# First stage: hidden activations transposed by DMA, with a longer lag between the steps of a tile

### What is the reference?

```python
x = x + _L0_gnn_ref(_layernorm(x, axis=-1), adj, ...)

def _L0_gnn_ref(x, adjacency, epsilon, W1, b1, rms_weight, W2, b2):
    neighbor_sum = jnp.einsum('bnm,bmd->bnd', adjacency, x)
    agg = epsilon * x + neighbor_sum
    h = jnp.einsum('bnd,dh->bnh', agg, W1) + b1        # 128 -> 512
    h = jax.nn.silu(_rmsnorm(h, rms_weight))           # over the 512
    out = jnp.einsum('bnh,hd->bnd', h, W2) + b2        # 512 -> 128
    return out
```

### What does the change do?

The halves of the hidden values are now taken before the transpose: ScalarE copies `A_H` to the high half and VectorE subtracts, both in the untransposed layout in SBUF (`A_HALVES`, two buffers of 128 x 1,024 fp16, 256 KB each). A DMA on SyncE's queue, with `transpose=True`, turns each into `A_TURNED` (four buffers, one per tile of a group). TensorE's four fp32 transposes a tile are gone. The first product may use four PSUM banks (2 to 5) instead of two, VectorE normalises two tiles behind the first product instead of one, the halves are made three behind, and the second product comes six behind instead of three. Some instructions change their place in each engine's list, and the adjacency transposes of a group are made a group earlier.

```diff
@@ -217,6 +217,7 @@
 
         a2 = Carve(WORK[:, 0:WORK_A])
         A_XN = [a2.take(PER, D) for _ in range(2)]
+        A_TURNED = [a2.take(2 * CH, P, dt=F16) for _ in range(PER)]
         A_XH = [a2.take(PER, D, dt=F16) for _ in range(2)]
         A_XL = [a2.take(PER, D, dt=F16) for _ in range(2)]
         A_GH = [a2.take(WIDE, dt=F16) for _ in range(2)]
@@ -233,8 +234,7 @@
         hidden_at = a2.at
 
         A_H = [a2.take(HID) for _ in range(4)]
-        A_HH = [a2.take(CH, P, dt=F16) for _ in range(2)]
-        A_HL = [a2.take(CH, P, dt=F16) for _ in range(2)]
+        A_HALVES = [a2.take(2, HID, dt=F16) for _ in range(2)]
         A_JUNK = [a2.take(HID, dt=F16) for _ in range(2)]
 
         rows = Carve(WORK[:, hidden_at:])
@@ -343,6 +343,7 @@
         piece_scaled, piece_lo = sem("piece_scaled"), sem("piece_lo_ready")
 
         load = [sem("load_even"), sem("load_odd")]
+        turned = [sem(f"A_turned_{t}") for t in range(PER)]
         store = [sem("store_even"), sem("store_odd")]
 
 
@@ -352,7 +353,7 @@
             "adjT", "adj_hi", "adj_lo",
             "agg", "agg_hi", "agg_lo",
             "h", "sq", "seps", "rs", "norm",
-            "silu", "hT", "hT_hi", "hT_lo",
+            "silu", "h_hi", "h_lo",
             "y", "x1")}
         B = {k: sem("B_" + k) for k in (
             "mv", "veps", "rstd", "nb", "xn", "xT", "xT_hi", "xT_lo",
@@ -449,7 +450,24 @@
                     sp.dma_start(S_EXP[:, L1_PIECE:, FF + c * D:FF + (c + 1) * D],
                                  ew2_in.rearrange("e (c p) d -> c p e d", p=P)[c]).then_inc(w_experts_l1, 16)
 
-            over_groups(sp, a_load, 4, 0)
+            def a_turn(g, t):
+                n = g.tile(t)
+                sp.wait_ge(A["h_lo"], n + 1)
+                reached(sp, A["y"], n - 3)
+                sp.dma_start(A_TURNED[t], A_HALVES[t % 2].rearrange("p a b -> p (a b)"), transpose=True).then_inc(turned[t], 16)
+
+            def a_body(g):
+                for t in range(PER):
+                    g3, t3 = behind(g, t, 3)
+                    if g3.live():
+                        a_turn(g3, t3)
+                    if t == 1 and g.plus(3).live():
+                        a_load(g.plus(3))
+
+            for n in range(3):
+                a_load(Group(0, n))
+            for n in range(GROUPS + 1):
+                a_body(Group(0, n))
 
             sp.wait_ge(zeroed, 1)
             spare = BLOCKS - TILES
@@ -588,11 +606,12 @@
 
             def a_body(g):
                 for t in range(PER):
+                    if t == 0 and g.plus(1).live():
+                        a_xlo(g.plus(1))
                     if g.live():
                         n = g.tile(t)
                         power(A_RS[t % 2], A_SE[t % 2], A["seps"], n + 1, A["rs"], 1)
                     if t == 0 and g.plus(1).live():
-                        a_xlo(g.plus(1))
                         a_offd(g.plus(1))
                     if t == 2 and g.plus(2).live():
                         a_rstd(g.plus(2))
@@ -733,33 +752,34 @@
 
             def a_body(g):
                 for t in range(PER):
+                    g2, t2 = behind(g, t, 2)
+                    g3, t3 = behind(g, t, 3)
+                    if g3.live():
+                        n = g3.tile(t3)
+                        act.wait_ge(A["silu"], n + 1)
+                        past, tp = behind(g3, t3, 2)
+                        reached(act, turned[tp], past.n * 16 + 16)
+                        nc.scalar.activation(A_HALVES[t3 % 2][:, 0], A_H[t3], ACT.Copy).then_inc(A["h_hi"], 1)
+                    if g2.live():
+                        n = g2.tile(t2)
+                        act.wait_ge(A["norm"], n + 1)
+                        nc.scalar.activation(A_H[t2], A_H[t2], ACT.Silu).then_inc(A["silu"], 1)
+                    if t == 0 and g.plus(1).live():
+                        xn_hi(g.plus(1))
                     if g.live():
                         n = g.tile(t)
                         act.wait_ge(A["h"], n + 1)
                         reached(act, A["rs"], n - 1)
                         reached(act, A["sq"], n - 1)
 
-                        nc.scalar.activation(A_JUNK[t % 2], PS[:, 2 + t % 2, :], ACT.Square, scale=UNSCALE * HID ** -0.5,
+                        nc.scalar.activation(A_JUNK[t % 2], PS[:, 2 + t, :], ACT.Square, scale=UNSCALE * HID ** -0.5,
                                              accum_out=A_SS[t % 2]).then_inc(A["sq"], 1)
-                    if t == 0 and g.plus(1).live():
-                        adj_hi(g.plus(1))
-                    g1, t1 = behind(g, t, 1)
-                    g2, t2 = behind(g, t, 2)
-                    if g2.live():
-                        n = g2.tile(t2)
-                        act.wait_ge(A["hT"], n + 1)
-                        reached(act, A["y"], n - 1)
-                        nc.scalar.activation(A_HH[t2 % 2], PS[:, 4 + t2 % 2, :].rearrange("p (a b) -> p a b", b=P), ACT.Copy).then_inc(A["hT_hi"], 1)
-                    if t == 0 and g.plus(1).live():
-                        xn_hi(g.plus(1))
+                    if t == 3 and g.plus(2).live():
+                        adj_hi(g.plus(2))
+                    if t == 2 and g.plus(1).live():
+                        agg_hi(g.plus(1))
                     if t == 1 and g.plus(-1).live():
                         piece(g.plus(-1))
-                    if g1.live():
-                        n = g1.tile(t1)
-                        act.wait_ge(A["norm"], n + 1)
-                        nc.scalar.activation(A_H[t1], A_H[t1], ACT.Silu).then_inc(A["silu"], 1)
-                    if t == 2 and g.plus(1).live():
-                        agg_hi(g.plus(1))
                 if isinstance(g.n, int) and g.n == GROUPS - 1:
                     late_hi()
 
@@ -767,6 +787,7 @@
             xn_hi(Group(0, 0))
             near_hi()
             agg_hi(Group(0, 0))
+            adj_hi(Group(0, 1))
             over_groups(act, a_body, 2, 1)
 
 
@@ -1032,34 +1053,33 @@
             def a_body(g):
                 up = g.plus(1)
                 for t in range(PER):
-                    g1, t1 = behind(g, t, 1)
                     g2, t2 = behind(g, t, 2)
+                    g3, t3 = behind(g, t, 3)
                     if t == 0 and up.live():
                         a_xn(up)
-                    if g1.live():
-                        n = g1.tile(t1)
+                    if g2.live():
+                        n = g2.tile(t2)
                         dve.wait_ge(A["rs"], n + 1)
-                        reached(dve, A["hT"], n - 3)
-                        nc.vector.scalar_tensor_tensor(A_H[t1], PS[:, 2 + t1 % 2, :], A_RS[t1 % 2][:, 0:1], RMSW[:],
+                        reached(dve, A["h_lo"], n - 3)
+                        nc.vector.scalar_tensor_tensor(A_H[t2], PS[:, 2 + t2, :], A_RS[t2 % 2][:, 0:1], RMSW[:],
                                                        ALU.mult, ALU.mult).then_inc(A["norm"], 1)
+                    if g3.live():
+                        n = g3.tile(t3)
+                        dve.wait_ge(A["h_hi"], n + 1)
+                        nc.vector.tensor_tensor(A_HALVES[t3 % 2][:, 1], A_H[t3], A_HALVES[t3 % 2][:, 0], ALU.subtract).then_inc(A["h_lo"], 1)
+                    if t == 0 and up.live():
+                        a_adjlo(up)
+                    if t == 1 and up.live():
+                        a_deg(up)
                     if t == 2 and g.plus(2).live():
                         a_stats(g.plus(2))
+                    if t == 3 and up.live():
+                        a_agglo(up)
                     if g.live():
                         dve.wait_ge(A["sq"], g.tile(t) + 1)
                         nc.vector.tensor_scalar(A_SE[t % 2], A_SS[t % 2], RMS_EPS, None, ALU.add).then_inc(A["seps"], 1)
-                    if t == 3 and up.live():
-                        a_agglo(up)
-                    if t == 1 and up.live():
-                        a_adjlo(up)
-                    if g2.live():
-                        n = g2.tile(t2)
-                        dve.wait_ge(A["hT_hi"], n + 1)
-                        reached(dve, A["y"], n - 1)
-                        nc.vector.tensor_tensor(A_HL[t2 % 2], PS[:, 4 + t2 % 2, :].rearrange("p (a b) -> p a b", b=P), A_HH[t2 % 2], ALU.subtract).then_inc(A["hT_lo"], 1)
-                    if t == 1 and up.live():
-                        a_deg(up)
-                    if t == 3 and g.plus(-1).live():
-                        a_out(g.plus(-1))
+                    if t == 3 and g.plus(-2).live():
+                        a_out(g.plus(-2))
                     if isinstance(g.n, int) and g.n == GROUPS and t == 0:
                         dve.wait_ge(A["agg"], GROUPS)
                         dve.wait_ge(A["x1"], 1)
@@ -1088,7 +1108,7 @@
             near_lo()
             a_stats(g0.plus(1))
             a_agglo(g0)
-            over_groups(dve, a_body, 2, 1)
+            over_groups(dve, a_body, 2, 2)
 
 
             def b_stats(g):
```

(38 more changed lines are left out.)

### What does the profiler show before the change?

How to read it: one execution, slowest core, us unless ns; L and a number is a source line. 1 busy time by engine, 2 the same in 40 slices (tenths; PEclk the granted TensorE clock), 3 DMA queues, 4 the chain that set the end, 5 groups by cost and what they waited for, 6 DMA issues and landing times. The chain is left out here.

```text
span 872.8 us, 24394 instructions
## 1 busy us (share of the span) xinstructions
PE 727.8 (83%) x7911; PEld 506.4 (58%) x7911; DVE 569.3 (65%) x1894; ACT 558.9 (64%) x1156; POOL 382.4 (44%) x408
## 2 busy tenths in 40 slices
PE   2999999999589999559999953899985699999982
PEld 1566666666323333136666631677765598888882
DVE  4688888887625554555555525899975467777762
ACT  2677777777567777257777723577654467777771
POOL 4565665565205666700000018778710024444444
PEclk9999999999689999779999985555555699999997
DMA  3911110100000111236666731111100577777771
GB/s 90 235 40 36 36 30 24 36 18 2 24 1 26 40 37 40 76 119 222 229 237 231 269 113 44 39 34 34 38 1 0 214 257 279 274 270 264 268 264 37
DMA packets 99703, 98.86 MB, mean 113 GB/s; under 512 B 18444, under 2 KB 71604, under 8 KB 99640
## 3 DMA queue, kind: packets, MB, share of 16 engines
q1 hardware_dynamic: 94576, 88.89, 30.4%
q0 software_dynamic: 4096, 8.40, 3.1%
q10 hardware_dynamic: 968, 0.79, 0.3%
HBM read 20.71 MB, written 14.16 MB: 40 GB/s over the span
## 5 line engine op out<-in xcount | busy, mean ns | idle before, releaser
L564 POOL TENSOR_TENSOR WORK<-WORK,NEGH 128x4 f32<-128x4 f32 (+1 forms) x144 | 116.1, 810 | 207.7 <-DVE WORK L989 131.3
L638 POOL DMA_INDIRECT WORK<-rows_out,POS x64 | 63.6, 994 | 165.9 <-DMA rows_out<-XN 148.4
L1220 DVE TENSOR_TENSOR XN<-XN 128x512 f16<-128x512 f32 x72 | 49.9, 692 | 54.8 <-ACT XN L838 54.8
L1432 PE MATMUL PS<-WORK,XN 128*128 128x128 f16 (+1 forms) x544 | 80.2, 210 | 0.0
L1433 PE MATMUL PS<-WORK,XN 128*128 128x128 f16 (+1 forms) x544 | 79.6, 208 | 0.0
L1434 PE MATMUL PS<-WORK,XN 128*128 128x128 f16 (+1 forms) x544 | 79.4, 207 | 0.0
L742 ACT ACTIVATE WORK<-PS 128x512 f16<-128x512 f32 x64 | 38.2, 597 | 51.7 <-PE PS L1434 51.2
L776 ACT ACTIVATE WORK<-X,WORK 128x128 f32<-128x128 f32 x128 | 52.6, 489 | 29.0 <-DVE WORK L1005 29.0
L622 POOL DMA_INDIRECT rows_in<-XN,POS x64 | 62.4, 975 | 18.7 <-issue 17.7
L924 ACT ACTIVATE PS<-PS 128x512 f32<-128x512 f32 x64 | 37.6, 588 | 49.6 <-PE PS L1434 49.5
L835 ACT ACTIVATE XN<-PS,FB 128x512 f32<-128x512 f32 x72 | 48.8, 678 | 29.5 <-PE PS L1434 29.5
(11 more groups left out here) (306 smaller groups left out, 2636.8 us busy)
## 6 DMA issues: line engine op xcount, KB each, us to landing
WORK<-WEXP SPq DMA_DIRECT2D x72, 288.0 KB, 2.5
XN<-WEXP SPq DMA_DIRECT2D x64, 256.0 KB, 2.4
WORK<-WEXP SPq DMA_DIRECT2D x32, 256.0 KB, 2.4
XN<-rows_in SPq DMA_DIRECT2D x72, 64.0 KB, 1.8
rows_out<-XN SPq DMA_DIRECT2D x18, 256.0 KB, 2.9
X<-x SPq DMA_DIRECT2D x16, 256.0 KB, 2.7
WEXP<-WEXP SPq DMA_DIRECT2D x16, 256.0 KB, 2.3
SLOT<-WEXP SPq DMA_DIRECT2D x16, 256.0 KB, 2.3
```

The costliest lines, as they stand in the source:

```text
L564: nc.gpsimd.tensor_tensor(dst, src, NEGH[:, 0:k], ALU.pow).then_inc(s_out, 1)
L638: nc.gpsimd.indirect_dma_start(out=C_Y[g.parity][:, t], out_offset=None, in_=ROWS_OUT[:, :], in_offset=bass.IndirectOffsetOnAxis(ap=POS[:, ...
L1220: nc.vector.tensor_tensor(S_HL[q.parity][:, c], S_H[:, c], S_HH[q.parity][:, c], ALU.subtract).then_inc(S["h_lo"], 1)
L1432: nc.tensor.matmul(dst, lhs[0], rhs[0], start=start, stop=False)
```

### What were the times without the change?

| | before |
|---|---|
| time, median of 3 runs | 870.82 us |
| the profiled execution: its time / its span | 874.57 / 872.8 us |
| PE busy | 727.8 us (83%) |
| DVE busy | 569.3 us (65%) |
| ACT busy | 558.9 us (64%) |
| POOL busy | 382.4 us (44%) |
| DMA moved | 98.86 MB, mean 113 GB/s |

### What happened to the run time?

The edit cost 1.3% of the run time.

The changed kernel takes 882.91 us (median of 4 runs, 881.17 to 884.54), against 871.91 us for the kernel before, run beside it: ratio 1.0131, 95% interval 1.0088 to 1.0174. It is slower by 11 us. The forecast was 857 us.

A forecast was written before the change was run, and what follows sets the result against it. The prediction took TensorE to bound the first stage before the change and VectorE after it. Its terms summed as 871 - 21 (shorter groups) + 4 (late start) + 3 (longer end) = 857 us, range 838 to 895.

The forecast's parts named there:

- TensorE bounds the stage, and four transposes give back 0.53 us a tile: First stage: TensorE, busy 38.32 of 40 us, binds; removing its transposes frees 2.1 us a group, leaving about 9.8.
- VectorE then binds with 10.6 us of work, 11.1 with imperfect joints: minus 21 us: First stage: VectorE becomes the bound; a group falls from 12.48 to 11.1 us, 1.4 less in each of 15 groups.
- The subtraction keeps its size when it reads SBUF instead of PSUM: First stage, VectorE: its subtraction was assumed to take as long from SBUF, within 10.6 us of work a group.
- The first transposes stand behind the weights: plus 4 us: Start of the first stage: transposing transfers queue on SyncE behind three weight transfers of 7.6 to 8.4 us; first tiles wait.
- Six tiles of lag lengthen the end: plus 3 us: End of the first stage: the second product, six tiles behind, lengthens it by 3 us.
- The transposing transfer was the open term, and 6 us of it the way to a slower kernel: First stage: transfer time unknown, break-even 4.9 us; at 6 us a tile needs 3.65, total 905 us; chance of slower 0.27.
- The danger that was named: First stage: with two buffers of halves, copy, subtraction and a 6 us transfer pace each tile, adding 0.53 us in 64.

### Why was the prediction wrong?

The forecast was 857 us, and the change took 882.9, against 871.9 before. **The main cause: in its first stage the changed kernel does not turn TensorE's freed time into shorter groups, because VectorE waits about 2 us a group in a ring of in-order instruction lists; a group takes 12.67 us where it took 12.50. With that gain missing, a late start and a longer end make the kernel slower.** With the square moved between the high half and SiLU and the row sum moved one step later, and every transpose still done by DMA, a group takes 11.62 us and the kernel 872.3; with the last layer's expert weights also loaded earlier it takes 864.5.

The forecast was 14 us less than before; the two profiled executions show 10 us more. The middle of the stage accounts for most of the difference: the forecast took 21 us from it, and from the fourth group's first product to the last tile's it gave 0.5. The start lost 8.6 us instead of 4 and the end 8.1 instead of 3, and the later stages, which were to stay as they are, were 6.2 us shorter.

- *TensorE bounds the stage, and four transposes give back 0.53 us a tile.* Right as far as it goes. After the change TensorE waits at the group's boundary (1.36 us for VectorE's low half of the aggregate). That it can even fall to 1.2 GHz there, for about 7 us in three of ten groups, was not forecast, but it costs the group nothing: one with that stretch took 12.91 us and one at full clock throughout 12.90.
- *VectorE then binds with 10.6 us of work, 11.1 with imperfect joints: minus 21 us.* This is the step that failed. The work is right: 33.58 / 40 x 12.67 = 10.6 us. The joints are 2 us, not 0.5. VectorE waits 1.3 us a group for GpSimd's mask of the adjacency, which stands behind an operation that waits for ScalarE, and 0.6 us for ScalarE's square, which stands behind a SiLU that waits for VectorE's normalising. Adding up busy time and taking the largest engine left out what the new order does. No single move was enough: with VectorE's row sum one step later alone the kernel took 898.1 us, with ScalarE's square between high half and SiLU alone 887.3 (VectorE's wait for the mask grew from 1.3 to 1.8 us a group), with the two together 872.3.
- *The subtraction keeps its size when it reads SBUF instead of PSUM.* Right alone (683 ns in the change, 687 before), wrong in company. In the changed kernel it is GpSimd that pays: its subtraction of expert weights, begun 0.01 us behind VectorE's, takes 1,690 ns instead of 1,159, and its mask 1,468 instead of 1,272. With the row sum moved alone VectorE pays for the overlap with the expert weights, 1.46 us instead of 0.68. This is why a wait that is taken away comes back in part. The Trainium skill, "SBUF — State Buffer", section "SBUF: two separate sides", says that a VectorE operation with two SBUF inputs and a GpSimd operation that reads SBUF take a shared port pair in turn, and that the later one blocks for the whole instruction. The trace agrees: with the row sum moved alone the subtraction began 0.24 us behind GpSimd's and ended 0.54 us behind its end, and those 0.54 us are near its 0.68 alone. Before the change it had one PSUM input, and where it overlapped a GpSimd operation on SBUF (begun at 125.58 and 126.05) it took 0.69 us and GpSimd's 1.16, neither held up.
- *The first transposes stand behind the weights: plus 4 us.* The mechanism was right, the size was not. The forecast counted three transfers of weights ahead, 2 MB; seven lay ahead, 4 MB. The first transposing transfer was issued at 38.90 and took 7.6 us to land, ScalarE waited 11.7 us for it, and the fourth group's first product was 8.6 us late. With 2 MB of them moved well ahead the wait is 5.5 us and the kernel takes 878.1 us, 4.8 less.
- *Six tiles of lag lengthen the end: plus 3 us.* Too small inside the stage. From the last first product to the last residual addition it takes 18.1 us instead of 10.1. In it the second products wait 6.7 us for transposing transfers, for which, from 85 to 205 us, no engine waited. What a shorter lag would change is not shown, since none was tried. Of the 16.2 us by which the stage ends late, 6.2 come back in the later stages, and the cause of that is open. It may be in part scatter between executions: in the eight variants of the changed kernel, with the same later stages, these took 633.9 to 642.0 us.
- *The transposing transfer was the open term, and 6 us of it the way to a slower kernel.* It takes 3.1 us. With 0.6 for the copy and 0.7 for the subtraction, half of 4.4 is 2.2 us a tile, under the 3.17 of the change. The danger that was named, a transfer that paces every tile, did not occur, and one that was not named did. The Trainium skill, "Advanced Engine Details and Errata", section "X-Bar Transpose (TRN2)", says that transposing transfers are as fast as regular ones; here a plain 256 KB lands in 2.8 us and a transposed one in 3.1, so the trace agrees to about a tenth.

### What carries over to other kernels?

When an engine is relieved, the next bound is not the busiest engine's work but its work plus its waits in the new order. Walk one step through every list, and look for an instruction that stands behind one waiting for the engine that waits for it; here two such rings had to be broken together, and each alone gained nothing. A move from PSUM to SBUF is priced with what GpSimd does at that moment, and a transfer that joins the inner loop is priced with all that stands ahead of it in its queue.

### What did the runs show of the hardware?

- A VectorE subtraction of 128 x 512 with both inputs in SBUF takes 0.68 us alone and 1.46 us when begun 0.24 us behind a GpSimd subtraction on SBUF; where VectorE's began first, by 0.01 us, it kept 0.68 us and GpSimd's took 1.69 instead of 1.16. In both the loss went to the one that began later.
- TensorE's clock was at 1.2 GHz behind a gap of 2.78 us at a group's boundary: a tile's two products took 3.53 us instead of 2.00. With a group of 11.62 us, where its waits for the aggregate were about 0.7 us, the granted clock stayed at 1.00 from 78 to 220 us. The length of the gap alone does not tell: in the changed kernel a gap of 1.45 us before 119.21 left the clock at 1.00, and one of 1.36 us before 131.75 was followed by some 7 us at 1.2 GHz.
- A transposing transfer of 256 KB from SBUF to SBUF landed in 3.1 us (median of 64), whether the group took 11.6 or 15.4 us; the first one, issued behind 4 MB of weights, took 7.6 us. SyncE's queue shows 1.23 us for its issue, against 0.52 us for a plain 256 KB.
